# Preparing four sequences for attention: seven PSUM uses in alternation, the router behind the next rows

**Profiler page.** How to read it: one execution, slowest core, us unless ns; L and a number is a source line. 1 busy time by engine, 2 the same in 40 slices (tenths; PEclk the granted TensorE clock), 3 DMA queues, 4 the chain that set the end, 5 groups by cost and what they waited for, 6 DMA issues and landing times.

```text
span 796.9 us, 17463 instructions
## 1 busy us (share of the span) xinstructions
PE 722.6 (91%) x5745; PEld 422.7 (53%) x5745; DVE 575.8 (72%) x977; ACT 450.5 (57%) x1090; POOL 255.3 (32%) x306
## 2 busy tenths in 40 slices
PE   7688977899999999999999999799999998989887
PEld 4455423444444444444444444599999973444344
DVE  4643687877877977977977977466666658999434
ACT  1434302557757756756766766566766646657541
POOL 2345510242443332332332332000000017666731
PEclk8768967999999999999999999899999999999799
DMA  8179954014526514413404403232222254211734
GB/s 212 28 159 225 234 186 55 20 35 82 105 68 108 112 51 81 76 32 56 76 17 71 76 26 63 57 97 69 66 69 66 69 127 73 52 39 48 177 90 129
DMA packets 64617, 69.31 MB, mean 87 GB/s; under 512 B 9934, under 2 KB 52430, under 8 KB 64490
## 3 DMA queue, kind: packets, MB, share of 16 engines
q1 hardware_dynamic: 60458, 60.08, 34.2%
q0 software_dynamic: 4096, 8.40, 4.2%
HBM read 41.11 MB, written 26.67 MB: 85 GB/s over the span
## 4 chain that ended last, share of the span: by engine, by line
PE 68%; DVE 14%; ACT 11%; issue 3%; DMA 3%; SPq 1%; POOL 0%; ACTq 0%; DVEq 0%; POOLq 0%
PE bank L1215 16%; PE bank L1230 15%; ACT probs L731 10%; PE bank L1272 9%; PE bank L1290 8%; DVE mx L839 6%; PE bank L1191 6%; PE bank L1126 3%; PE bank L1198 3%; PE bank L1141 1%; DVE xn_all L985 1%; DMA k_high<-slots_out_d,slot 1%; PE bank L1281 1%; PE bank L1114 1%; PE bank L1160 1%
## 5 line engine op out<-in xcount | busy, mean ns | idle before, releaser
L731 ACT ACTIVATE probs<-bank 128x512 f32<-128x512 f32 (+3 forms) x768 | 319.4, 494 | 221.8 <-PE bank L1215 219.4
L839 DVE TENSOR_REDUCE mx<-bank 128x2 f32<-128x1024 f32 (+3 forms) x320 | 348.3, 1115 | 75.4 <-PE bank L1198 64.2
L1215 PE MATMUL bank<-stack 64*128 64x512 f32 (+3 forms) x768 | 238.8, 433 | 37.2 <-ACT probs L731 27.8
L1215 PEld LDWEIGHTS bank<-stack 64*128 64x128 f32 x768 | 107.7, 187 | 216.5 <-ACT probs L731 156.7
L632 POOL TENSOR_SCALAR_AFFINE_SELECT probs<-probs 128x512 f32<-128x512 f32 x128 | 81.8, 640 | 437.8 <-ACT probs L731 437.6
L1191 PE MATMUL bank<-stack 64*128 64x512 f32 (+3 forms) x768 | 177.7, 390 | 1.5 <-DVE mx L839 1.4
L1230 PE MATMUL bank<-probs,vst 128*32 128x512 f32 (+3 forms) x1536 | 167.6, 509 | 1.1 <-POOL probs L632 1.0
L1191 PEld LDWEIGHTS bank<-stack 64*128 64x128 f32 x768 | 90.9, 191 | 13.4 <-DVE mx L839 8.1
L1272 PE MATMUL bank<-tiles_s,staged 128*128 128x128 f32 x576 | 79.7, 282 | 0.7 <-ACT tiles_s L736 0.7
L1290 PE MATMUL bank<-staged,q_high 128*128 128x128 f32 x576 | 76.7, 276 | 0.5 <-DVE k_high L1018 0.5
L1198 PE MATMUL bank<-masks_b 64*128 64x128 bf16 (+1 forms) x1024 | 77.1, 211 | 0.0
(11 more groups left out here) (131 smaller groups left out, 475.1 us busy)
## 6 DMA issues: line engine op xcount, KB each, us to landing
stack<-parts_d SPq DMA_DIRECT2D x96, 128.0 KB
slots_in_d<-const_s SPq DMA_DIRECT2D x4, 1152.0 KB, 10.5
tiles_s<-slots_in_d SPq DMA_DIRECT2D x72, 64.0 KB, 1.8
slots_out_d<-k_high SPq DMA_DIRECT2D x72, 64.0 KB, 1.6
early<-in_w_experts SPq DMA_DIRECT2D x8, 514.0 KB
stack<-parts_d SPq DMA_DIRECT2D x64, 64.0 KB
parts_d<-probs SPq DMA_DIRECT2D x8, 512.0 KB, 6.1
heads_d<-xnT SPq DMA_DIRECT2D x124, 18.0 KB
```

The lines of the kernel that those rows point to most:

```text
L731: nc.scalar.activation(probs[n % 3][:, h, q0:HALF], st_of(at)[:, 0:HALF - q0], ACT.Exp, scale=SCALE).then_inc(s["probs_made"], 1)
L839: v.tensor_reduce(to, src.rearrange("p g (a k) -> p g a k", k=w), AX_X, ALU.max, negate=True).then_inc(s["scores_read"], 1)
L1215: mm(st_of(at)[:, 0:HALF - q0], kstk[r][g][:, hp, kb * P:(kb + 1) * P], qstk[r][g][:, hp, c * HALF + q0:(c + 1) * HALF], start=True, stop=True
```

**Timings so far.**

| what | value |
|---|---|
| median of 3 runs | 796.76 us (793.59 to 798.33) |
| the profiled execution's own time | 798.68 us |
| its span | 796.9 us |
| mean granted TensorE clock | 0.942 |
| TensorE (PE) busy | 722.6 us, 91% |
| VectorE (DVE) busy | 575.8 us, 72% |
| ScalarE (ACT) busy | 450.5 us, 57% |
| GpSimd (POOL) busy | 255.3 us, 32% |

**Computes.**

```python
xn = _layernorm(x, axis=-1)          # x: 4 sequences x 1024 rows x 128
x = x + attention(xn) + ffn(xn)
# attention: q, k, v = xn @ W.T, 16 heads of 8; rope on q and k
#   softmax(q k^T / sqrt(8)) with a causal mask, times v, times Wo.T
# ffn: 4096 rows x 8 experts, the 2 best per row
logits = jnp.einsum('tc,ec->te', x_flat, router_w)
probs = jax.nn.softmax(logits, axis=-1)
top_w, top_idx = jax.lax.top_k(probs, K)
top_w = top_w / (jnp.sum(top_w, axis=-1, keepdims=True) + 1e-09)
h = jax.nn.relu(jnp.einsum('tc,efc->tef', x_flat, w1) + b1[None])
y = jnp.einsum('tef,ecf->tec', h, w2) + b2[None]
sel = jnp.take_along_axis(y, top_idx[:, :, None], axis=1)
out = jnp.einsum('tkc,tk->tc', sel, top_w)
```

**Modification.** The order of a sequence's seven PSUM uses becomes transposed rows, q, swapped q, k, swapped k, v, logits, with the next sequence's transposed rows between v and logits, and `place_of` gives them the two places in strict alternation. VectorE takes the statistics and normalisation of sequences 2 and 3 at other points, ScalarE its copies in another order. Eleven score tiles of unit 0 instead of nine are prepared among the sequences. The counts go to bank 3 and the transposed gates to bank 2, from which VectorE copies them before the remaining maxima. The throw-away matmuls go from 28, 30, 1, 6, 16 to 30, 45, 1, 10, 22, with 6 new ones behind the first transposes. Unit 0's first eight score matmuls wait for the copied gates instead of for the places; TensorE waits for the places behind them. Left out below are the declared semaphore names.

```diff
...
@@ -285,8 +285,13 @@
         def plan_of(u, j):
             return (plan_0 if isinstance(u, int) and u == 0 else plan)[j]
 
-        PREPARED = {(2, "k"): 1, (2, "ks"): 1, (2, "v"): 1, (3, "logits"): 1, (3, "q"): 1, (3, "qs"): 1, (3, "k"): 1,
-                    (3, "ks"): 1, (3, "v"): 1}
+        PREPARED = {(2, "k"): 1, (2, "ks"): 1, (2, "v"): 1, (2, "logits"): 1, (3, "q"): 1, (3, "qs"): 1, (3, "k"): 1,
+                    (3, "ks"): 1, (3, "v"): 1, (3, "logits"): 2}
+
+        def place_of(b, stage):
+
+            return pair[(7 * b + ("turned", "q", "qs", "k", "ks", "v", None, "logits").index(stage)) % 2
+                        if stage != "turned" else (7 * b - (b > 0)) % 2]
 
         def items_at(b, stage):
 
@@ -296,7 +301,7 @@
             first = sum(PREPARED[k] for k in keys[:keys.index((b, stage))])
             return range(first, first + PREPARED[b, stage])
 
-        WARM = [28, 30, 1, 6, 16]
+        WARM = [30, 45, 1, 10, 22, 6]
 
         HALFWAY = (LAST + 1) * MI + sum(ahead == 2 for step in plan for ahead, _ in step)
 
@@ -669,18 +674,19 @@
 
                 act.wait_ge(s["xnT_made"], b + 1)
                 if b >= 2:
-                    act.wait_ge(s["v_made"], b - 1)
-                nc.scalar.copy(xnTs[b % 2], pair[0]).then_inc(s["xnT_ready"], 1)
+                    act.wait_ge(s["logits_made"], b - 1)
+                nc.scalar.copy(xnTs[b % 2], place_of(b, "turned")).then_inc(s["xnT_ready"], 1)
 
             def keep_logits(b):
                 act.wait_ge(s["logits_made"], b + 1)
                 nc.scalar.copy(logits[:, b * T:(b + 1) * T, :],
-                               pair[0][:, 0:T * E].rearrange("p (t e) -> p t e", e=E)).then_inc(s["logits_copied"], 1)
+                               place_of(b, "logits")[:, 0:T * E].rearrange("p (t e) -> p t e", e=E)
+                               ).then_inc(s["logits_copied"], 1)
 
             def keep_values(b):
                 act.wait_ge(s["v_made"], b + 1)
                 nc.scalar.copy(v_all[:, b * G:(b + 1) * G, :, :].rearrange("p g t e -> p t g e"),
-                               pair[1].rearrange("p (t g e) -> p t g e", t=T, g=G)).then_inc(s["v_copied"], 1)
+                               place_of(b, "v").rearrange("p (t g e) -> p t g e", t=T, g=G)).then_inc(s["v_copied"], 1)
 
             def high(b, n):
                 tile, r, first = ((high_q, rope_q, "q_first"), (high_k, rope_k, "k_first"))[n]
@@ -698,23 +704,23 @@
 
             nc.scalar.activation(table_s[:, 0:1], eps_s[:], ACT.Sqrt).then_inc(s["table_loaded"], 1)
             roots(0)
+            turned(0)
             roots(1)
-            turned(0)
-            keep_logits(0)
-            roots(2)
             act.wait_ge(s["zeros_ready"], 1)
             clear_stack(0)
             for b in range(B):
                 high(b, 0)
+                if b == 0:
+                    roots(2)
                 keep_values(b)
                 if b + 1 < B:
                     turned(b + 1)
+                high(b, 1)
+                keep_logits(b)
                 if b == 0:
                     roots(3)
                     nc.scalar.activation(table_s[:, 1:2], eps_s[:], ACT.Exp).then_inc(s["table_loaded"], 1)
-                high(b, 1)
                 if b + 1 < B:
-                    keep_logits(b + 1)
                     clear_stack(b + 1)
             act.wait_ge(s["rt_shifted"], 1)
             nc.scalar.activation(rt[1], rt[0], ACT.Exp).then_inc(s["rt_exped"], 1)
@@ -818,16 +824,16 @@
                 v.tensor_tensor(r[b % 2], ps, sin_s, ALU.mult).then_inc(s[used], 1)
 
             def cos_q(b):
-                cosine(b, "q_made", "q_used", pair[1], turned_q, 1)
+                cosine(b, "q_made", "q_used", place_of(b, "q"), turned_q, 1)
 
             def sin_q(b):
-                sine(b, "qs_made", "qs_used", parts_written[0], pair[0], rope_q)
+                sine(b, "qs_made", "qs_used", parts_written[0], place_of(b, "qs"), rope_q)
 
             def cos_k(b):
-                cosine(b, "k_made", "k_used", pair[1], turned_k, 2)
+                cosine(b, "k_made", "k_used", place_of(b, "k"), turned_k, 2)
 
             def sin_k(b):
-                sine(b, "ks_made", "ks_used", parts_written[1], pair[0], rope_k)
+                sine(b, "ks_made", "ks_used", parts_written[1], place_of(b, "ks"), rope_k)
 
             def read_item(u, r, n):
                 hp, subs = ITEMS[n]
@@ -850,14 +856,13 @@
             normalise(1)
             dve.wait_ge(s["tab_loaded"], 16 * 2)
             cos_q(0)
+            sin_q(0)
             row_stats(2)
-            sin_q(0)
+            cos_k(0)
+            sin_k(0)
             normalise(2)
-            cos_k(0)
             row_stats(3)
-            sin_k(0)
             for b in range(1, B):
-                early_items(b, "logits")
                 cos_q(b)
                 early_items(b, "q")
                 sin_q(b)
@@ -869,6 +874,7 @@
                 sin_k(b)
                 early_items(b, "ks")
                 early_items(b, "v")
+                early_items(b, "logits")
 
             k = Steps(dve, s["rt_step"])
 
@@ -909,6 +915,9 @@
             step(v.tensor_tensor(gates[:], one1, wide(share[:, 0, :]), ALU.mult))
             step(v.tensor_tensor(m1, one2, wide(share[:, 1, :]), ALU.mult))
             v.tensor_tensor(gates[:], gates[:], m1, ALU.add).then_inc(s["chosen_ready"], 1)
+            dve.wait_ge(s["logits_made"], B)
+            dve.wait_ge(s["gT_made"], 1)
+            v.tensor_copy(gT.rearrange("p a b -> p (a b)"), bank[:, 2, 0:2 * P]).then_inc(s["gT_kept"], 1)
 
             dve.wait_ge(s["consts_ready"], 1)
 
@@ -1048,8 +1057,8 @@
 
             total, upto, place, _ = rt2
             et = "p (e t) -> p e t"
-            earlier = bank[:, 0, 0:NT * E].rearrange("p (t e) -> p t e", e=E)
-            inblock = bank[:, 0, NT * E:2 * NT * E].rearrange("p (t e) -> p e t", e=E)
+            earlier = bank[:, 3, 0:NT * E].rearrange("p (t e) -> p t e", e=E)
+            inblock = bank[:, 3, NT * E:2 * NT * E].rearrange("p (t e) -> p e t", e=E)
             dve.wait_ge(s["counted"], 1)
             step(v.tensor_copy(total.rearrange(et, e=E), inblock))
 
@@ -1078,8 +1087,7 @@
                                  starts.unsqueeze(2).broadcast_to([P, TILES, E]), ALU.is_le))
             step(v.reduce_sum(ends, below, AX_X))
             step(v.tensor_scalar(expert[:], ends, float(E - 1), None, ALU.min))
-            dve.wait_ge(s["gT_made"], 1)
-            v.tensor_copy(gT.rearrange("p a b -> p (a b)"), bank[:, 1, 0:2 * P]).then_inc(s["routed"], 1)
+            dve.sem_inc(s["routed"], 1)
 
             for n in range(AT_START):
                 read_item(1, 1, n)
@@ -1118,12 +1126,12 @@
                 if b:
                     pe.wait_ge(s["ks_used"], b)
                 for t in range(T):
-                    last = nc.tensor.transpose(pair[0][:, t * P:(t + 1) * P], xn_all[:, b * T + t, :], ident)
+                    last = nc.tensor.transpose(place_of(b, "turned")[:, t * P:(t + 1) * P], xn_all[:, b * T + t, :], ident)
                 last.then_inc(s["xnT_made"], 1)
 
-            def project_rows(b, w, ps, made):
+            def project_rows(b, w, stage, made):
                 for c in range(2):
-                    last = mm(pair[ps][:, c * HALF:(c + 1) * HALF], w_proj[:, w, :],
+                    last = mm(place_of(b, stage)[:, c * HALF:(c + 1) * HALF], w_proj[:, w, :],
                               xnTs[b % 2][:, c * HALF:(c + 1) * HALF], start=True, stop=True)
                 last.then_inc(s[made], 1)
 
@@ -1137,41 +1145,41 @@
 
             def sequence(b):
                 pe.wait_ge(s["xnT_ready"], b + 1)
-                for t in range(T):
-                    last = mm(pair[0][:, t * E:(t + 1) * E], xnTs[b % 2][:, t * P:(t + 1) * P], w_router[:],
-                              start=True, stop=True)
-                last.then_inc(s["logits_made"], 1)
-                early_items(b, "logits")
+                project_rows(b, 0, "q", "q_made")
+                early_items(b, "q")
                 if b:
-                    pe.wait_ge(s["v_copied"], b)
-                project_rows(b, 0, 1, "q_made")
-                early_items(b, "q")
-                pe.wait_ge(s["logits_copied"], b + 1)
-                project_rows(b, 1, 0, "qs_made")
+                    pe.wait_ge(s["logits_copied"], b)
+                project_rows(b, 1, "qs", "qs_made")
                 early_items(b, "qs")
                 pe.wait_ge(s["q_used"], b + 1)
-                project_rows(b, 2, 1, "k_made")
+                project_rows(b, 2, "k", "k_made")
                 early_items(b, "k")
                 pe.wait_ge(s["qs_used"], b + 1)
-                project_rows(b, 3, 0, "ks_made")
+                project_rows(b, 3, "ks", "ks_made")
                 early_items(b, "ks")
                 pe.wait_ge(s["k_used"], b + 1)
                 for t in range(T):
```

(32 more changed lines are left out.)

**Forecast.** Before the first attention unit no single engine was the bound for long, but a relay between TensorE, VectorE and ScalarE. The terms 8 + 2 + 2 + 2 - 2 + 3 - 1 = 14 us gave 782.5 us, range 774 to 791.

**Effect.** Faster: a run takes 2.8% less time than it did.

The changed kernel takes 773.8 us (median of 5 runs, 771.74 to 781.64) against 796.76 us (median of 5 runs, the three of the table above and two more): a ratio of 0.9723 with a 95% interval of 0.9694 to 0.9751, or 20 to 24 us less. The execution that was profiled is the slowest of the five (781.64 us); a second profile, further down, is of a run of 773.79 us.

The account below looks back on a forecast made before the run.

Parts of the forecast that it names:

- The second sequence's projections start 8 us sooner: First two sequences: router behind the next transposes (3.5 us) and VectorE's work off the path, 8 us sooner in all.
- Sequence 1 gains 2 us by the clock, the later boundaries 2 us: Sequence 1: less waiting keeps more at 2.4 GHz, 2 us; later boundaries: copy under router matmuls, 1 us each, 2 us.
- The last logits come late, 2 us lost: Before the routing: the last logits come behind the last values and a ScalarE copy, 2 us lost.
- Two early tiles give back 2 us, more throw-away matmuls cost 1: Behind the routing: two fewer score tiles, 2 us gained; added throw-away matmuls at low clock could cost 1 us.
- Unit 0 no longer waits, 3 us: Unit 0's start: a 4.1 us wait for the places goes, counted as 3 us because VectorE's maxima bound the first steps.
- The way to the other side: At the routing: late logits and half-clock matmuls lose what the first sequences gave, 801 us; chance of slower 0.04.
- That the throw-away matmuls made the first sequences short by holding the clock: First sequences, follow-up theory: without the added matmuls the clock falls and at least half the gain goes, 785 us or more.
- that VectorE, being busy without a gap, bounds the start whatever its order: Sequences 0 and 1, follow-up reading: VectorE's old order hardly moves sequence 1's end, 773 to 777 us; no chance given.

**Why the prediction had the side right and the size too small.**

The forecast was 782.5 us, 14 us less, with 774 to 791 as the range; measured were 773.8 us, a ratio of 0.9723 (0.9694 to 0.9751), which is 20 to 24 us less. So the time lies just inside the range, at its lower end. The mechanism was right: the preparation of the four sequences is a relay in which VectorE and TensorE waited for each other, and the new order closes most of the gaps. **The main cause of the gain are the two orders, the router behind the next transposes and VectorE's order in sequence 0: put back together, the rest kept, the kernel took 789.8 us and 16 of the 23 us were gone** (10 to 23 by the ends of the two intervals; put back singly: 783.8 us for the router, 779.2 us for VectorE's order). With the router go the alternation of the two PSUM places and ScalarE's copies of the logits; what these give without it was not tested. The traces agree: at the end of unit 0's preparation, when the places are worked out, 15.0 of the 24.8 us that had been gained by then were gone. In the traces VectorE carries out the same 71 instructions from 10.2 us to sequence 1's first cosine product; before it was busy for 17.94 of 35.40 us, after for 22.02 of 22.90. What else gained in the sequences is ScalarE's root of sequence 1, which no longer delays the first copy, and TensorE's clock, which stays up where the waits are gone.

Term by term, with the first profile of the changed kernel and in brackets a second one where it differs (the last values are the copy of v of sequence 3, the last of 0 to 3; the joined maxima end unit 0's score tiles):

- *The second sequence's projections start 8 us sooner.* This is the step that failed most: they start at 26.22 [26.48] instead of 41.79 us, 15.6 us sooner. Three stretches make it up. First, q of sequence 0 starts at 12.45 instead of 17.88, 5.4 us: 3.4 for the router at half clock, as counted (put back alone, at a clock of 1.00, it cost 1.8), and 2.0 because ScalarE's first copy of transposed rows no longer waits for the root of sequence 1, which waits for x (copy at 11.36 instead of 13.40). That swap was in the diff, and the forecast did not cost it. With that root alone put back the kernel took 778.2 us, and the last values were copied 3.4 us later. Second, from there to the transposes of sequence 1 it is 10.7 instead of 17.4 us: VectorE's order, 6.7 us, of which the forecast had counted 4.5 (with this order alone put back it is 17.3 us again, at a clock of 1.00). Third, from those transposes to the projections it is 3.1 instead of 6.5 us, and the forecast counted nothing here. A router stands in this stretch in both kernels, now that of sequence 0, so the 3.4 us are not its absence: 0.9 us are TensorE's wait for the copy, under which the router now runs (0.23 instead of 1.10 us), and 2.5 the clock, at which the same transposes take 1.04 instead of 1.94 us and the router 1.95 instead of 3.58. With the router alone put back in front of q, at full clock, the stretch is 4.0 us.
- *Sequence 1 gains 2 us by the clock, the later boundaries 2 us.* From the start of sequence 1's projections to the copy of the last values it is 47.6 [45.9] instead of 52.4 us: 4.8 [6.4] us. The two terms held as a sum. With the router alone put back this stretch took 53.8 us, with both orders put back 51.5: so its gain is the router's place with the clock (0.89 [0.96] instead of 0.82), and VectorE's order has no part in it (46.4 us with that order put back). It could have been more: the normalisation that was moved there takes 8.46 us instead of 4.24, beside GpSimd's sums and splits, and TensorE waits 4.43 us for the cosine product behind it.
- *The last logits come late, 2 us lost.* From the copy of the last values to the routing it is 5.9 [5.8] instead of 1.7 us, 4.2 more. But 2.36 us of that are the maxima of the two added early tiles, which lie there: with the two orders, nine tiles and the old throw-away counts it is 3.3 us, 1.6 lost. This term held.
- *Two early tiles give back 2 us, more throw-away matmuls cost 1.* From the routing to the joined maxima it is 21.9 [22.0] instead of 28.6 us, 6.7 us gained. 2.5 are the two tiles, 1.26 us each before, which were paid for in front of the routing. 2.2 are two steps of the routing, 0.42 and 0.43 instead of 1.86 and 1.17 us, as GpSimd's splits have ended when they begin. 1.1 are the nine maxima that are left, 1.14 instead of 1.26 us each, at a clock of 0.98 and not 0.66: 45 throw-away matmuls fill the wait for the routing. So the two terms are better read from the last values to the joined maxima: 30.3 us before, 31.8 with the two orders, nine tiles and the old counts, 30.1 with eleven tiles and the old counts, 27.8 in the changed kernel. The tiles gave 1.7 us, as forecast, and the matmuls gave 2.3 where the forecast had them lose 1. In the time the counts cannot be told from nothing: with them alone put back the kernel took 777.1 us, and its interval (0.9709 to 0.9800) overlaps the change's own.
- *Unit 0 no longer waits, 3 us.* As the only change to the kernel before it gave 0.9 to 4.1 us. In the changed kernel's traces nothing of it is left: from the places to unit 1's first heads it took 51.8 [48.9] us, against 49.5 before. It goes with TensorE's clock, 0.80 [0.90] there: the same work took 44.8 us in the three kernels with one or both orders put back, at a clock of 1.00. No run shows why the clock fell in the one and not in the other. With the wait put back the copy of unit 1's first heads was 1 us later in the trace, and the time was 7 us longer, with the rest in stages that this edit does not touch. Such stages differ in span from one execution to the next of the same kernel (617.4 and 614.0 us from that copy to the end), so I take the trace for the better witness, without proof.
- *The way to the other side: the routing starts no sooner and the matmuls run at half clock.* Forecast at 801 us, without a sum. The routing starts 16 us sooner (79.7 against 95.8); the late logits took 1.6 us of what the sequences gave, and the matmuls kept the clock up instead of running at half of it.

Two rivals fell. That the throw-away matmuls made the first sequences short by holding the clock: with their counts put back the clock was 1.00 from 14 to 22 us all the same, and the last values were copied at 72.6 us against 72.4. And that VectorE, being busy without a gap, bounds the start whatever its order: with the old order it idled 7.43 us before sequence 1's first cosine product, and the time rose to 779.2 us. The parts do not add up: the two orders as nearly the only change gave 9.2 us and not 16. There ScalarE's root leaves TensorE waiting 3.50 us and at a clock of 0.58 in the next 8 us, the stretch behind the routing keeps its 28.5 us, and unit 0 keeps its wait. And the losses in the time from single parts put back (10.1 for the router, 5.6 for VectorE's order, 7.1 for unit 0's wait, 4.6 for ScalarE's root, 3.5 for the counts) sum to more than the whole 23 us, so no single one of them is known to better than a few us.

**What to carry to other kernels.**

In a relay between engines, list for each hand-over what runs between the producer's last instruction and the consumer's first, and move everything that this consumer doesn't need, however short, behind the next hand-over: here 2 us of router per sequence and 6 us of VectorE's work in other places made 16 us. Cost every swap in a diff, also on an engine that is idle most of the time: ScalarE was busy for 0.8 of the 4 us from 10 to 14 us, and a 0.3 us root there held the whole start, because it waited for a transfer in front of a copy that did not. And price the work where it lands: the normalisation that left the path doubled in length, from 4.24 to 8.46 us, beside GpSimd.

**What the runs showed of the hardware that I had not expected.**

- The same eight normalising instructions of VectorE took 2.13 us with GpSimd idle, 4.24 us beside one GpSimd sum of 2.35 us, and 8.46 us beside three GpSimd instructions of 2.36, 2.35 and 2.35 us. A two-input VectorE step of 0.42 us took 1.86 and 2.52 us beside GpSimd's splits. For the normalisation the excess (2.1 and 6.3 us) is about the time that GpSimd worked, and one of its instructions alone, begun with a GpSimd sum of 2.34 us, took 2.42. The Trainium skill's page "SBUF — State Buffer", section "Who interferes with whom", says that VectorE contends with GpSimd for a shared port pair in its two-port modes, where whoever issues first blocks the other for a whole instruction, and with two SBUF inputs beside a GpSimd instruction that reads SBUF; the trace agrees, with these numbers. Beside a GpSimd memset of 1.80 us (from 79.88 us in the changed kernel), which reads nothing, the two-input step kept its 0.42 us.
- TensorE's granted clock was 0.50 (1.2 GHz) from 14.4 to 22.0 us in the kernel before, behind a wait of 3.13 us, and 0.58 from 14 to 22 us with the two orders as nearly the only change, behind one of 3.50 us; it was 1.00 (2.4 GHz) behind a wait of 1.10 us in the changed kernel with the old throw-away counts, and 0.79 behind 2.20 us with ScalarE's root put back and six throw-away matmuls in front. A wait of 2.4 us more (3.50 against 1.10) thus cost far more than itself: 6.1 us up to the last values. The Trainium skill's page "TensorE: Matmul & The Clock Gate", Part 1, says that the slow clock is the default and that activity releases the fast one; the trace agrees in both directions: in the kernel before the clock rose to 0.94 from 22 to 30 us, after TensorE had been busy for 7.55 of the 7.6 us at half clock.
- One execution of the changed kernel ran unit 0's first steps at 0.54 for 18 us, another at 0.79 for 16 us, and three kernels that differ only in what went before ran them at 1.00. From the places to unit 1 the same work took 51.8, 48.9 and 44.8 us for it. No run here tells what makes the difference.
